# Expert tiles in pairs, a gate product in fewer pieces, and another order of work in the first attention

## The chip, the cores and the metric

The kernel runs on the 8 cores of one Trainium2 chip. The batch of 16 images is split, two images ("element 0" and "element 1") to a core; the cores do not talk to each other. The metric is the device time of the slowest core in microseconds. The profile shows one execution on the slowest core, core 7.

## The reference, cut to what matters

A row-by-row convolutional LSTM over a 16x16 image of 96 channels with a skip product, a group normalisation with a separable mixing map, and then two layers, each an attention and a mixture of experts, on 256 tokens of 96 channels per image:

```
t = t + attention(layernorm(t))      # layer 0: 6 heads of 16, causal; layer 1: likewise, 64-wide blocks of weights
t = t + experts(layernorm(t))

scores = x @ gate_w + gate_b                      # 4 experts
probs  = softmax(scores); masked = top-2 of probs, renormalised
h   = gelu(x @ w1[e] + b1[e])                     # 96 -> 384, every expert for every token
y   = h @ w2[e] + b2[e]                           # 384 -> 96
out = sum over e of masked[e] * y[e]
```

Here "layer 0" and "layer 1" are the indices `l` of the code.

## The kernel before, in words

Every engine runs a program written out by hand, in order; semaphores tie them together. Nothing is planned by a tool, so the order of the lines in each engine's block is the order of the work.

**Splitting.** A product that has to be near to float32 is made of three fp32r products: high weights with high tokens (`xh`), low weights with high tokens, high weights with low tokens (`xl`). ScalarE (ACT) rounds a value to its high part, VectorE (DVE) subtracts to get the low part. The low parts of the weights are made in chunks by `low_part` on DVE, wherever the order of DVE has a place for one.

**PSUM.** Of the eight banks four belong to each element (`own_bank(b, k)`). Bank 0 holds transposed tokens and the gate scores, banks 1 and 2 the hidden tiles of the experts (`HIDDEN`), banks 3 and 0 in turn the outputs of the experts (`Y`). In the attention bank pairs hold the scores of a pair of heads, and banks 1 to 3 the three projections of queries and keys (`project_qk`, one per pair of heads).

**Attention** of one element: three `project_qk`, rounded by ACT (`round_qk`, line 428) and split by DVE (`split_qk`, line 1171); `scores` for each of three pairs of heads, of which DVE takes a maximum per block (`reduce_scores`, line 1177; `make_shift` puts the maxima into a tile that TensorE transposes in `transpose_shift` and ACT copies in `copy_shift`); then `shifted_scores` (the transposed scores with the shift subtracted), `exp` on ACT for six heads, `weighted_values` for two groups of three heads, `copy_pv`, `transpose_pv`, `normalise_heads` on DVE (a reciprocal and two multiplies), `transpose_heads`, `copy_heads`, `project_heads`, and `add_attention` on DVE. In layer 0 the attention of element 0 is woven into that of element 1 by hand (lines 880 to 903 of TensorE, 475 to 485 of ACT, 1287 to 1301 of DVE). Behind it come a normalisation (`norm_stats`, a power on GpSimd called POOL, `norm_apply`), `transpose_tokens`, and the rounding and splitting of tokens. `keep_warm` issues products whose results nobody reads.

**Experts** of one element: four experts of three tiles of 128 hidden columns make 12 tiles. `start_experts` makes hidden tile 0, the gate scores (`project_gates`: for each of two token tiles three products with four columns) and hidden tile 1. Then for each tile `i`: `expert_hidden(i + 2)` (three products of 256 columns), and `expert_out(i)` (two f32 products, each in two passes; at an expert's first tile a product that puts the bias there). ACT's `gelu(i)` stands between the two. Hidden tiles use the two banks in turn, so tile `i + 2` waits for `gelu(i)`; the activated tiles use three buffers, so `gelu(i)` waits for `expert_out(i - 3)`. Between the tiles stand steps of others: in element 0's run the rest of element 1's attention (`transpose_pv` ahead of tile 1, `transpose_heads` ahead of tile 2, `project_heads` ahead of tile 4, `transpose_tokens` ahead of tile 9), and `start_experts` of element 1 ahead of tile 11; in element 1's run of layer 0 the projections and scores of element 0's next attention (tiles 4 to 11).

**Gates** on DVE are a chain of 13 steps, each waiting for the last by a semaphore (`gate_steps`): a maximum and differences from PSUM, a power on POOL, then shares, ranks and weights. `add_expert` adds an expert's output times its gate.

The LSTM and the mixing, about 43 us, are not touched.

## Time and profile before

| what | value |
|---|---|
| median of 3 runs | 144.88 us (144.6 to 150.53) |
| the profiled execution's own time | 144.38 us |
| its span on core 7, first to last instruction | 142.6 us |
| spans of the eight cores | 141.3 to 142.6 us |
| granted TensorE clock, mean of each core | 0.997 to 1.000 |
| attention of layer 0 beside the first projections, core 7 | 49.7 to 67.7 us |
| experts of layer 0, element 0, element 1 | 67.7 to 80.5, 80.5 to 97.3 us |
| attention of layer 1 | 97.3 to 114.8 us |
| experts of layer 1, element 0, element 1 | 114.8 to 127.5, 127.5 to 139.3 us |

How to read it: PE is TensorE's matmuls, PEld its weight loads, which overlap the matmuls; DVE is VectorE, ACT ScalarE, POOL GpSimd. In a timeline a row has the start in us from the span's start, the duration, the engine, the line of the code, the operation with output and inputs, the shape, a count where like instructions are merged, and in brackets the idle time before it with what ended it. The ends of matmuls are modelled, so the distance between two starts tells more than a duration.

### The profile page before, as it was taken

The page shows a single profiled execution, that of the slowest core. Times are in us where ns is not written, and L with a number is a line of the kernel's source. Part 1 is how long each engine was busy: PE and PEld are TensorE (multiplying, and loading weights), DVE is VectorE, ACT ScalarE, POOL GpSimd, SP SyncE. Part 2 cuts the span into 40 slices and gives each one's busy share as a digit, 9 for nine tenths or more (in the row PEclk, how much of TensorE's full clock was granted, in tenths as well). Part 3 has the DMA queues.
Part 4 walks back from the last instruction along what each step waited for, and adds up shares of the span by engine and source line. Part 5 has one row for each costly group of instructions (what it writes and reads, how often), then busy time and mean ns, then how long its engine had stood idle before and what let it go on. Part 6 is the DMA issues. An engine that isn't in the chain of part 4 may idle for free.

```text
span 142.6 us, 3647 instructions; the slowest of 8 cores (141.3 to 142.6 us)
## 1 busy us (share of the span) xinstructions
PE 135.7 (95%) x1425; PEld 112.5 (79%) x1425; DVE 90.2 (63%) x352; ACT 82.0 (57%) x224; POOL 19.9 (14%) x40
## 2 busy tenths in 40 slices
PE   6999999999998999999999999999899999999992
PEld 5677777775665888676899999998667769999991
DVE  3247777857887797594178777796287435844711
ACT  4125667776773658358455556756762757555542
POOL 7812000000023000001401060001000121104000
PEclk9999999999999999999999999999999999999999
DMA  4999970000000000000000000000000000000001
GB/s 119 236 312 315 323 280 15 7 0 5 0 0 0 7 0 0 0 5 0 0 0 5 0 0 2 5 0 2 0 5 0 0 5 0 0 0 5 0 0 55
DMA packets 1632, 6.08 MB, mean 43 GB/s; under 512 B 224, under 2 KB 656, under 8 KB 1360
## 3 DMA queue, kind: packets, MB, share of 16 engines
q1 hardware_dynamic: 1344, 5.58, 13.0%
q10 hardware_dynamic: 272, 0.28, 0.6%
q8 instruction: 11, 0.18, 0.5%
q14 instruction: 5, 0.04, 0.1%
HBM read 5.66 MB, written 0.20 MB: 41 GB/s over the span
## 4 chain that ended last, share of the span: by engine, by line
PE 71%; DVE 18%; ACT 6%; issue 2%; POOL 1%; DVEq 0%
PE psum L537 13%; PE psum L859 11%; PE psum L572 5%; PE psum L840 5%; PE psum L794 4%; PE psum L844 4%; PE psum L841 3%; DVE blk_max L1181 3%; ACT probs_T L450 2%; PE psum L692 2%; PE psum L769 2%; PE psum L785 2%; ACT neg_high L435 2%; PE psum L730 2%; PE psum L554 2%
## 5 line engine op out<-in xcount | busy, mean ns | idle before, releaser
L467 ACT ACTIVATE act_h<-psum,ffn_w 128x256 f32<-128x256 f32 x48 | 22.5, 474 | 17.6 <-PE psum L844 17.2
L537 PE MATMUL psum<-idle 128*128 128x512 f32 (+1 forms) x91 | 29.8, 444 | 1.2 <-DVE idle L981 1.2
L859 PE MATMUL psum<-ffn_w,act_h 128*128 128x96 f32 x192 | 27.9, 271 | 0.0
L859 PEld LDWEIGHTS psum<-ffn_w,act_h 128*128 128x128 f32 x192 | 25.0, 191 | 0.1
L537 PEld LDWEIGHTS psum<-idle 128*128 128x128 f32 x91 | 17.1, 208 | 5.8 <-issue 1.8
L840 PE MATMUL psum<-xh,w_high 128*128 128x256 f32 x48 | 17.3, 361 | 0.3
L329 POOL TENSOR_TENSOR ln_rstd<-ln_var,half_neg 128x2 f32<-128x2 f32 x8 | 5.6, 698 | 59.9 <-DVE ln_var L1153 59.8
L844 PE MATMUL psum<-xl,w_high 128*128 128x256 f32 x48 | 13.8, 289 | 0.0
L841 PE MATMUL psum<-xh,w_low 128*128 128x256 f32 x48 | 13.5, 280 | 0.0
L1181 DVE TENSOR_REDUCE blk_max<-psum 128x6 f32<-128x768 f32 x12 | 11.4, 953 | 3.0 <-PE psum L739 2.8
L572 PEld LDWEIGHTS psum<-hid,lstm_w 112*48 112x48 f32 x240 | 9.3, 124 | 4.4 <-DVE hid L1103 4.4
L435 ACT ACTIVATE neg_high<-psum,const 112x256 fp32r<-112x256 f32 x24 | 9.5, 478 | 4.2 <-PE psum L696 3.7
L450 ACT ACTIVATE probs_T<-psum 128x384 f32<-128x384 f32 x24 | 9.9, 497 | 3.3 <-PE psum L785 3.3
L572 PE MATMUL psum<-hid,lstm_w 112*48 112x32 f32 x240 | 10.9, 211 | 0.4 <-DVE hid L1103 0.3
L1262 DVE SCALAR_TENSOR_TENSOR tok<-psum,gate,tok 128x96 f32<-128x96 f32 x28 | 7.6, 311 | 5.4 <-PE psum L859 5.1
L840 PEld LDWEIGHTS psum<-xh,w_high 128*128 128x128 f32 x48 | 9.2, 191 | 1.6 <-issue 1.5
L1174 DVE TENSOR_TENSOR qk_split<-psum,neg_high 112x512 fp32r<-112x512 f32 x12 | 8.1, 689 | 3.6 <-ACT neg_high L435 3.5
L844 PEld LDWEIGHTS psum<-xl,w_high 128*128 128x128 f32 x48 | 9.0, 188 | 0.4 <-DVE xl L1169 0.3
L841 PEld LDWEIGHTS psum<-xh,w_low 128*128 128x128 f32 x48 | 9.2, 191 | 0.0
L335 POOL TENSOR_TENSOR g_exp<-euler,g_diff 128x8 f32<-128x8 f32 x4 | 6.5, 1636 | 17.6 <-DVE g_diff L1225 17.6
L377 ACT ACTIVATE zero_gf<-psum 112x32 f32<-112x32 f32 x16 | 3.2, 199 | 9.7 <-PE psum L572 6.4
L572 PE MATMUL psum<-hid,ws_mid 112*48 112x32 f32 x120 | 7.8, 209 | 0.0
(180 smaller groups left out, 283.2 us busy)
## 6 DMA issues: line engine op xcount, KB each, us to landing
ffn_w<-in_ffn SPq DMA_DIRECT2D x2, 1544.0 KB, 15.6
att_w<-in_att SPq DMA_DIRECT2D x2, 432.0 KB, 11.3
const<-in_const SPq DMA_DIRECT2D x1, 761.5 KB, 7.8
lstm_w<-in_lstm SPq DMA_DIRECT2D x1, 252.4 KB, 5.0
lstm_w<-in_lstm SPq DMA_DIRECT2D x1, 252.0 KB, 4.1
image<-in_x ACTq DMA_DIRECT2D x1, 192.0 KB, 4.4
out<-out_sb SPq DMA_DIRECT2D x1, 96.0 KB, 1.7
ws_mid<-in_lstm SPq DMA_DIRECT2D x1, 48.0 KB, 5.4
```

The costliest lines, as they stand in the source:

```text
L435: last = nc.scalar.activation(neg_high[:, b, j, a, :], own_bank(b, QK[j])[0:GM, a * T:(a + 1) * T], ACT.Copy, scale=neg)
L450: nc.scalar.activation(probs_T[:, b, h, :], shifted_bank(b, h // 2, h % 2)[:, 0:3 * HALF], ACT.Exp, scale=QK_SCALE[l]).then_inc(exp_done[b ...
L467: nc.scalar.activation(act_h[:, b, i % 3, :], own_bank(b, HIDDEN[i % 2])[:, 0:T], ACT.Gelu, bias=part(ffn_w[l], FFN_AT, "b1")[:, i:i + 1]) ...
L537: mm(bank[at][:, 0:n], idle[:, 0:HALF], idle[:, 0:n], start=True, stop=True)
L572: last = mm(gate_out(r, q)[:, :, 0, :], taps[tap][:, q, :], hid[:, r, :, tap:tap + W], start=False, stop=tap == 2, skip_group_check=True)
L840: mm(out, w1_high[l][:, w], xh[:, cols], start=True, stop=False)
L841: mm(out, w1_low[l][:, w], xh[:, cols], start=False, stop=False)
L844: mm(out, w1_high[l][:, w], xl[:, cols], start=False, stop=True).then_inc(h_mm[b], 1)
L859: last = mm(out[:, t, :], act_h[:, b, i % 3, t * HALF:(t + 1) * HALF], part(ffn_w[l], FFN_AT, "w2")[:, i * C:(i + 1) * C], start=False, st ...
L1174: tt(qk_split[:, b, j, :, :].rearrange("p a t -> p (a t)"), own_bank(b, QK[j])[0:GM, :], neg_high[:, b, j, :, :].rearrange("p a t -> p (a ...
L1181: nc.vector.tensor_reduce(blk_max[:, b, 2 * j:2 * j + 2, :], pair, AX.X, ALU.max).then_inc(s_max[b], 1)
L1262: last = stt((last_tok if final else tok)[:, at, :], out[:, t, :], gate_scalar[:, at, e, :], tok[:, at, :], ALU.mult, ALU.add)
```

## The change

- The gate scores: a tile `gw_split` holds the high and the low gate weights side by side, so that one product of `xh` with eight columns takes the place of two with four. For each token tile two products are left of three. The high and the low results come apart in PSUM, and DVE copies the low one and adds the high one (two more steps, 15 in all). `gw_split` is made in the last chunk of `low_part` by two more small instructions per layer.
- The experts' tiles in pairs: tiles 0 and 1 stay as they are; from tile 2 on both tiles of a pair are made one behind the other into the two halves of one bank, and both `gelu` of the pair wait for the second tile. There are four buffers for activated tiles instead of three.
- In layer 0's attention element 1's third projection (`project_qk(0, 1, 2)`) moves on TensorE from ahead of `project_v` to behind `shifted_scores` of element 0's second pair, its rounding on ACT between the fourth and the fifth `exp`, and its split on DVE behind the `low_part` chunk.
- There too: on TensorE `scores(1, 0)` comes behind `shifted_scores(0, 2)`, `scores(1, 1)` behind `weighted_values(0, 1)`, and `transpose_heads(0)` ahead of `project_v(1)`; on ACT `copy_v` of element 0 comes ahead of `copy_shift`, and `copy_heads` of element 0 ahead of element 1's copies; on DVE `normalise_heads(0)` comes ahead of the third `reduce_scores` of element 1 and its `make_shift`.

```diff
+        gw_split = [sb(f"gw_split{l}", [ROWS, 2, NE], F32R) for l in range(LAYERS)]
-        act_h = sb("act_h", [128, B, 3, T])
+        act_h = sb("act_h", [128, B, 4, T])
...
+        def hidden_out(b, i):
+            at, half = (i, 0) if i < 2 else ((i // 2 - 1) % 2, i % 2)
+            return own_bank(b, HIDDEN[at])[:, half * T:(half + 1) * T]
...
             def gate_powers(l, b):
-                pool.wait_ge(gate_step[b], GATE_STEPS * l + 2)
+                pool.wait_ge(gate_step[b], GATE_STEPS * l + 4)
...
             def gelu(l, b, i):
                 e = NI * l + i
-                act.wait_ge(h_mm[b], e + 1)
-                if e >= 3:
-                    act.wait_ge(y_mm[b], e - 2)
+                act.wait_ge(h_mm[b], e + 1 if i < 2 else NI * l + i // 2 * 2 + 2)
+                if e >= 4:
+                    act.wait_ge(y_mm[b], e - 3)
...
                 if l == 0:
-                    for j in range(NJ):
-                        round_qk(l, 1, j)
+                    round_qk(l, 1, 0)
+                    round_qk(l, 1, 1)
+                    copy_v(l, 0)
                     copy_shift(l, 0)
-                    copy_v(l, 0)
                     for h in range(NH):
                         exp(l, 0, h)
+                        if h == 3:
+                            round_qk(l, 1, 2)
                     copy_pv(l, 0)
+                    copy_heads(l, 0)
                     copy_v(l, 1)
                     copy_shift(l, 1)
-                    copy_heads(l, 0)
...
             def project_gates(l, b):
...
-                    mm(out, xh[:, tokens], w1_high[l][:, gw], start=True, stop=False)
-                    mm(out, xh[:, tokens], w1_low[l][:, gw], start=False, stop=False)
-                    last = mm(out, xl[:, tokens], w1_high[l][:, gw], start=False, stop=True)
+                    mm(out, xh[:, tokens], gw_split[l][:].rearrange("p a e -> p (a e)"), start=True, stop=False,
+                       skip_group_check=True)
+                    last = mm(out[:, 0:NE], xl[:, tokens], gw_split[l][:, 0, :], start=False, stop=True,
+                              skip_group_check=True)
...
             def expert_hidden(l, b, i):
-                if i >= 2:
-                    pe.wait_ge(gelu_done[b], e - 1)
+                pair = i // 2
+                if pair:
+                    pe.wait_ge(gelu_done[b], NI * l + max(2 * pair - 2, pair))
...
                     project_qk(l, 1, 1)
-                    project_qk(l, 1, 2)
                     project_v(l, 0)
                     transpose_shift(l, 0)
                     shifted_scores(l, 0, 0)
                     shifted_scores(l, 0, 1)
+                    project_qk(l, 1, 2)
+                    shifted_scores(l, 0, 2)
                     scores(l, 1, 0)
-                    shifted_scores(l, 0, 2)
                     weighted_values(l, 0, 0)
+                    weighted_values(l, 0, 1)
                     scores(l, 1, 1)
-                    weighted_values(l, 0, 1)
+                    transpose_pv(l, 0)
                     scores(l, 1, 2)
-                    transpose_pv(l, 0)
+                    transpose_heads(l, 0)
                     project_v(l, 1)
                     transpose_shift(l, 1)
-                    transpose_heads(l, 0)
                     shifted_scores(l, 1, 0)
                     project_heads(l, 0)
...
-                    if i + 2 < NI:
+                    if i % 2 == 0 and i + 2 < NI:
                         expert_hidden(l, 0, i + 2)
+                        expert_hidden(l, 0, i + 3)
...
             def low_part(l, which, c):
-                tt(low[:, a:z], whole[:, a:z], high[:, a:z].bitcast(F32), ALU.subtract).then_inc(w_split, 1)
+                ins = tt(low[:, a:z], whole[:, a:z], high[:, a:z].bitcast(F32), ALU.subtract)
+                if which and z == W1G:
+                    gw = slice(NI * HALF, W1G)
+                    copy(gw_split[l][:, 0, :], high[:, gw].bitcast(F32))
+                    ins = tt(gw_split[l][:, 1, :], whole[:, gw], high[:, gw].bitcast(F32), ALU.subtract)
+                ins.then_inc(w_split, 1)
...
                 def differences():
+                    step(copy(score, of_low))
+                    step(tt(score, of_high, score, ALU.add))
...
                     make_shift(l, 0)
-                    for j in range(NJ):
-                        split_qk(l, 1, j)
+                    split_qk(l, 1, 0)
+                    split_qk(l, 1, 1)
                     low_part(0, 1, 3)
+                    split_qk(l, 1, 2)
                     reduce_scores(l, 1, 0)
                     reduce_scores(l, 1, 1)
+                    normalise_heads(l, 0)
                     reduce_scores(l, 1, 2)
                     make_shift(l, 1)
-                    normalise_heads(l, 0)
                     low_part(0, 1, 2)
```

## Rows read from the trace of the kernel before

**Rows 1.** The page, costliest groups: count, busy us, mean ns, idle before, releaser.

```profile
L467 ACT ACTIVATE act_h<-psum,ffn_w 128x256 f32<-128x256 f32 x48 | 22.5, 474 | 17.6 <-PE psum L844 17.2
...
L840 PE MATMUL psum<-xh,w_high 128*128 128x256 f32 x48 | 17.3, 361 | 0.3
...
L841 PE MATMUL psum<-xh,w_low 128*128 128x256 f32 x48 | 13.5, 280 | 0.0
```

**Rows 2.** Busy time by stretch: stretch, length, engines, then granted clock, DMA share, GB/s.

```profile
49.70:67.70 18.00, 17.59 (x188) 13.64 (x187) 13.18 (x32) 11.41 (x26) 0.70 (x1) 1.00 0.00 1
...
127.50:139.30 11.80, 11.80 (x104) 11.62 (x103) 4.72 (x24) 5.70 (x12) 1.64 (x1) 1.00 0.00 1
```

**Rows 3.** Timeline of the weight loads in the last experts: one tile.

```profile
129.53 0.19 PEld L840 LDWEIGHTS psum<-xh,w_high 128*128 128x128 f32 x1
...
130.44 0.19 PEld L840 LDWEIGHTS psum<-xh,w_high 128*128 128x128 f32 x1
```

**Rows 4.** Chain that ended last, end of layer 0's attention: start, us, what.

```profile
62.89 0.61 PE psum L816 x4
...
65.76 1.12 PE psum L537 x4
```

**Rows 5.** Timeline of ACT in layer 0's attention.

```profile
52.34 1.57 ACT L435 ACTIVATE neg_high<-psum,const 112x256 fp32r<-112x256 f32 x4 [1.40 <-PE psum L696]
54.02 0.49 ACT L446 ACTIVATE shift_T<-psum 128x384 fp32r<-128x384 f32 x1
...
55.03 1.64 ACT L450 ACTIVATE probs_T<-psum 128x384 f32<-128x384 f32 x4 [0.30 <-PE psum L785]
56.95 0.87 ACT L450 ACTIVATE probs_T<-psum 128x384 f32<-128x384 f32 x2 [0.28 <-PE psum L785]
```

**Rows 6.** Timeline of PE there.

```profile
53.45 0.53 PE L748 MATMUL psum<-const,shift 128*128 128x128 f32 x3
...
57.66 0.33 PE L730 MATMUL psum<-qk_split 48*128 48x128 f32 x2
...
58.26 0.85 PE L794 MATMUL psum<-probs_T,vals 128*32 128x256 f32 x12
...
62.50 0.39 PE L785 MATMUL psum<-shift_T,neg_sel 64*128 64x384 f32 x2
```

**Rows 7.** Timeline of DVE there.

```profile
52.65 0.16 DVE L1189 TENSOR_TENSOR shift<-blk_max 128x6 f32<-128x6 f32 x1
...
58.37 0.96 DVE L1181 TENSOR_REDUCE blk_max<-psum 128x6 f32<-128x768 f32 x1 [1.24 <-PE psum L739]
59.75 0.96 DVE L1181 TENSOR_REDUCE blk_max<-psum 128x6 f32<-128x768 f32 x1 [0.42 <-PE psum L739]
...
60.90 0.23 DVE L1194 RECIPROCAL den<-psum 128x12 f32<-128x12 f32 x1
61.16 0.42 DVE L1198 TENSOR_TENSOR heads<-psum,den 128x96 f32<-128x96 f32 x2
```

**Rows 8.** Timeline of the weight loads in layer 0's experts.

```profile
68.17 0.19 PEld L826 LDWEIGHTS psum<-w_high,xh 128*128 128x128 f32 x1
...
68.85 0.19 PEld L840 LDWEIGHTS psum<-xh,w_high 128*128 128x128 f32 x1
...
72.52 0.17 PEld L810 LDWEIGHTS psum<-const,heads 128*96 128x96 f32 x2 [0.22 <-DVE heads L1198]
...
81.06 0.19 PEld L844 LDWEIGHTS psum<-xl,w_high 128*128 128x128 f32 x1 [0.25 <-DVE xl L1169]
```

**Rows 9.** Timeline of POOL and DVE beside the gates of element 0.

```profile
69.50 1.64 POOL L335 TENSOR_TENSOR g_exp<-euler,g_diff 128x8 f32<-128x8 f32 x1 [3.89 <-DVE g_diff L1225]
...
71.78 0.23 DVE L1194 RECIPROCAL den<-psum 128x12 f32<-128x12 f32 x1 [2.36 <-PE psum L804]
```

**Rows 10.** Timeline of DVE at the end of layer 0's experts.

```profile
92.11 0.69 DVE L1174 TENSOR_TENSOR qk_split<-psum,neg_high 112x512 fp32r<-112x512 f32 x1 [0.92 <-ACT neg_high L435]
...
95.82 0.96 DVE L1181 TENSOR_REDUCE blk_max<-psum 128x6 f32<-128x768 f32 x1
```

More of the change, by code:

```diff
@@ L180, in build @@
         ones_r = sb("ones_r", [ROWS, HALF], F32R)
-        act_h = sb("act_h", [128, B, 3, T])
+        act_h = sb("act_h", [128, B, 4, T])
         euler = sb("euler", [128, TILES * NE])
+        g_score = sb("g_score", [128, TILES, NE])
         g_max = sb("g_max", [128, TILES])
@@ L235, in build @@
         REFL_PLAN = (None,) * 3 + tuple((j, j + 2) for j in range(0, H, 2)) + (None,) * 5
-        GATE_STEPS = 13
+        GATE_STEPS = 15
         ROUND_ROWS = ((3, 6), (9, 11))
@@ L463, in gelu @@
                 e = NI * l + i
-                act.wait_ge(h_mm[b], e + 1)
-                if e >= 3:
-                    act.wait_ge(y_mm[b], e - 2)
-                nc.scalar.activation(act_h[:, b, i % 3, :], own_bank(b, HIDDEN[i % 2])[:, 0:T], ACT.Gelu,
+                act.wait_ge(h_mm[b], e + 1 if i < 2 else NI * l + i // 2 * 2 + 2)
+                if e >= 4:
+                    act.wait_ge(y_mm[b], e - 3)
+                nc.scalar.activation(act_h[:, b, i % 4, :], hidden_out(b, i), ACT.Gelu,
                                      bias=part(ffn_w[l], FFN_AT, "b1")[:, i:i + 1]).then_inc(gelu_done[b], 1)
@@ L820, in project_gates @@
             def project_gates(l, b):
-                gw = slice(NI * HALF, W1G)
                 pe.wait_ge(xl_done[b], 2 * (l + 1))
@@ L824, in project_gates @@
                     tokens = slice(b * T + t * HALF, b * T + (t + 1) * HALF)
-                    out = own_bank(b, GATE)[:, t * NE:(t + 1) * NE]
-                    mm(out, xh[:, tokens], w1_high[l][:, gw], start=True, stop=False)
-                    mm(out, xh[:, tokens], w1_low[l][:, gw], start=False, stop=False)
-                    last = mm(out, xl[:, tokens], w1_high[l][:, gw], start=False, stop=True)
+                    out = own_bank(b, GATE)[:, 2 * t * NE:2 * (t + 1) * NE]
+                    mm(out, xh[:, tokens], gw_split[l][:].rearrange("p a e -> p (a e)"), start=True, stop=False,
+                       skip_group_check=True)
+                    last = mm(out[:, 0:NE], xl[:, tokens], gw_split[l][:, 0, :], start=False, stop=True,
+                              skip_group_check=True)
                 last.then_inc(gate_mm[b], 1)
@@ L838, in expert_hidden @@
                 w = slice(i * HALF, (i + 1) * HALF)
-                out = own_bank(b, HIDDEN[i % 2])[:, 0:T]
+                out = hidden_out(b, i)
                 mm(out, w1_high[l][:, w], xh[:, cols], start=True, stop=False)
@@ L858, in expert_out @@
                 for t in range(TB):
-                    last = mm(out[:, t, :], act_h[:, b, i % 3, t * HALF:(t + 1) * HALF],
+                    last = mm(out[:, t, :], act_h[:, b, i % 4, t * HALF:(t + 1) * HALF],
                               part(ffn_w[l], FFN_AT, "w2")[:, i * C:(i + 1) * C], start=False, stop=k == NK - 1,
@@ L956, in _ @@
                             project_v(l + 1, 0)
-                    if i + 2 < NI:
+                    if i % 2 == 0 and i + 2 < NI:
                         expert_hidden(l, 1, i + 2)
+                        expert_hidden(l, 1, i + 3)
                     expert_out(l, 1, i)
@@ L1222, in differences @@
                     dve.wait_ge(gate_mm[b], l + 1)
-                    score = own_bank(b, GATE)[:, 0:TB * NE].rearrange("p (t e) -> p t e", e=NE)
+                    of_high, of_low = (own_bank(b, GATE)[:, 0:2 * TB * NE].rearrange("p (t a e) -> p t a e", a=2, e=NE)[
+                        :, :, a, :] for a in range(2))
+                    score = g_score[:, tiles]
+                    step(copy(score, of_low))
+                    step(tt(score, of_high, score, ALU.add))
                     step(nc.vector.tensor_reduce(high, score, AX.X, ALU.max))
```

## The prediction

> **What bounds the kernel now.** I read the page first, then the stretches, then timelines of single engines where the change works. On the page the reader is to see who waits for whom in the experts: before its 48 `gelu` ScalarE was idle for 17.6 us, and 17.2 of that ended with a hidden tile of TensorE [rows 1]. ScalarE waits for TensorE there. The stretches say how full TensorE is: in the last experts its weight loads were busy for 11.62 of 11.80 us, at a granted clock of 1.00, the upper level of 2.4 GHz [rows 2]. The timeline of loads gives the price of one: from one hidden tile to the next lie eight loads (three of the hidden tile, one of the bias, four of the output), and they start 0.91 us apart [rows 3]. That is 0.114 us a load, evenly, or 0.34 us for a hidden tile and 0.46 us for an output. So in the experts a load costs its distance of 0.114 us, and an order that keeps the loads wins only where TensorE stood still.
>
> In layer 0's attention the chain of waits runs through TensorE at its end: `project_heads` of element 0 (62.89), then what stands behind it on that engine, up to the warming products (65.76) ahead of `transpose_tokens` [rows 4]. All of it is in program order, so what delays `project_heads` by a microsecond delays the experts by one.
>
> **The change, part by part.** The sum is made against the profiled execution's own 144.38 us, which is 0.5 us under the median of the runs, 144.88.
>
> *The first attention, step by step.* TensorE gets to `transpose_shift(0)` without the six products of `project_qk(1, 2)`. It was at 53.45 [rows 6]; the shift on VectorE was ready at 52.65 + 0.16 = 52.81 [rows 7]; so it can start 0.59 us sooner, and so can the exps, at 54.44 for 55.03 [rows 5]. Four take 1.64 us, to 56.08. Then comes the moved `round_qk`, two instructions: 1.57 / 4 x 2 = 0.79 us, to 56.87, and two exps of 0.87 us, to 57.74. They ended at 56.95 + 0.87 = 57.82 [rows 5]. The head start is spent on the rounding.
>
> Now `scores(1, 1)`. It stood at 57.66, ahead of `weighted_values(0, 1)` at 58.26, in the gap while that waited for the last exp [rows 6]. Now it stands behind: 57.8 plus about 0.8 for `weighted_values` (row of 0.85, its tail overlapped) makes 58.6, which is 0.94 us later. VectorE's second maximum of element 1 began at 58.37 after 1.24 us of waiting for these scores [rows 7], so it moves too: 59.3 to 60.3. Next comes `normalise_heads(0)`, which took from 60.90 to 61.16 + 0.42 = 61.58, or 0.68 us: now 60.3 to 61.0. The heads are 0.6 us sooner, as the change says. But the third maximum follows only then, at 61.0 instead of 59.75 [rows 7], and the shift of element 1 is ready at about 62.2 instead of 60.9.
>
> Who waits for it: `transpose_shift(1)`, `copy_shift`, and the shift product inside `shifted_scores(1, 0)`, which ran at 62.50 [rows 6]. Behind 62.2 come 0.05 of hand-over, three transposes of 0.53 [rows 6] and a copy of 0.49 [rows 5], with hand-overs 63.4. And `project_heads(0)` stands on TensorE behind that product. The sooner heads wait there, and it goes out 0.9 us later, with everything of [rows 4]. Bounds: -0.3 us, if the heads' transposes were all that held 62.50 back; +1.3, if the whole lateness of the shift comes through. I take **+0.9**, the row of the product that `project_heads` follows.
>
> *Gates.* Two of six loads go in each of four places. They are 0.113 us apart there too: six from 68.17 to 68.85 [rows 8]. Eight loads make **-0.9 us**, on TensorE's own path. One load's busy time in that row is 0.19 us. By the Trainium skill's Perfetto Trace Analysis, Identifying the Most-Contended Engine, TensorE is to be judged by the busy share of its weight loads rather than of its matmuls; taken as the price of a load, that busy time would make the gates worth 8 x 0.19 = 1.5 us, and the sum 144.8. The trace shows these loads overlapping by 0.08 us each, so the distance decides.
>
> VectorE gets two more steps per gate. A small one took 0.16 us [rows 7]; with the semaphore I price one at 0.25, or 0.5 per gate. Behind them wait POOL's power and, in VectorE's order, the next normalisation. The cover is in [rows 9]: the power ended at 71.14, and VectorE, 2.36 us idle, turned first to the heads of element 1 until after 72. If the cover were gone, it would be 4 x 0.5 = 2.0 us. I take 0.
>
> *Pairs.* The loads are the same in number, so the steady run gains nothing. Both `gelu` now wait for the second tile, 0.34 us more. TensorE has the two outputs of the pair before and the two hidden tiles of the next to do, 14 loads or 1.6 us, before it asks for the first; a `gelu` takes 0.47 us [rows 1]. Covered. What the pairs do change is where other work stands among the tiles:
>
> - `transpose_pv(1)` comes behind hidden tiles 2 and 3 and the first output, 0.34 us later, and `transpose_heads(1)` has one hidden tile less ahead of it. TensorE already stood still 0.22 us there, waiting for VectorE's heads [rows 8]; the wait grows by the 0.34. There are two such rows, one per layer: **+0.7 us** (0 to 0.7).
> - `transpose_tokens` ahead of tile 9 and the third expert's output come a hidden tile later. `add_expert` waits for that output and stands ahead of element 1's token split, for which TensorE waits 0.25 us [rows 8]. VectorE's weight splits fill most of it: **+0.1** (0 to 0.34). The rounding on ScalarE, now behind a later `gelu`, has two outputs, 0.9 us, as cover.
> - At the end of layer 0 the third projection comes 0.34 us later. VectorE, idle for 0.92 us before its split at 92.11, then runs without a pause worth the name to the last maximum at 95.82 [rows 10], with two more small instructions of up to 0.17 us for `gw_split` in between. So element 0's shift comes at most 0.6 us later; some of it is slack before TensorE asks. I take **+0.25**, nearer the lower end.
>
> No DMA moves; SP's queue is untouched and POOL's order stays. The fourth activated buffer frees `gelu` of a wait that no row shows.
>
> The sum: 0.9 - 0.9 + 0.7 + 0.1 + 0.25 = +1.05, so 144.38 + 1.05 = **145.4 us**. That is a change inside 2%, about what a measurement of this kernel can tell from none.
>
> **The rivals.**
>
> *The sooner heads come through* (chance 0.15). If the third maximum is not late, because scores and maxima pack more tightly than I worked out, the attention gains 0.3 us instead of losing 0.9: 144.2. For it speaks that TensorE's `transpose_heads` sat right at the start of that chain; against it, that the three maxima, the normalisation and the shift are one queue on VectorE and the scores feeding it come later.
>
> *A hidden tile behind another starts better* (0.10). The first product of a hidden tile shows 361 ns, the second 280 [rows 1]. If the 0.08 us is a real restart behind an output, five fewer in each of four runs save 20 x 0.08 = 1.6 us: 143.8. Against it stand the even loads of [rows 3].
>
> *Slower: the clock falls* (0.04). TensorE's waits in the first attention grow by about 1 us, to a share under the 13.64 of 18.0 that its loads now fill at clock 1.00 [rows 2]. If the chip answered with the lower level, 1.2 GHz, from the later shift (62.2) to the warming products (65.8 + 0.9), some 4.5 us x 0.76 = 3.4 us of work would take twice as long: 148.8, past the 2% bound of 147.3 with six tenths of that. By TensorE: Matmul & The Clock Gate of the Trainium skill, Part 1, an idle engine drops to the half rate and activity releases it; no stretch of [rows 2] shows a drop.
>
> *The pairs feed later than I think* (0.06). If `gelu` of a pair came late for its output in the stretch where ScalarE also rounds three projections, each of three pairs could hold TensorE for the rounding of 0.79 us less its slack, half or so: +1.2, 146.6.
>
> **How the numbers follow.** The forecast has the remaining 0.65. My unknown terms reach from 144.38 - 0.3 - 0.9 = 143.2 to 144.38 + 1.3 - 0.9 + 0.7 + 0.34 + 0.6 = 146.4, without either being likely at its end. The range takes in both faster rivals, the slow feeding and the 0.5 us by which runs differ: 143.7 to 147.0. Left out are the falling clock and the ends of two favourable cases together. Faster by over 2% would need under 141.9, more than both faster rivals added: 0.03. Slower by over 2%: 0.05. Within: 0.92.
>
> **What would show it.** In the changed kernel: exps 4 and 5 of element 0 ending near 57.8; the heads of element 0 normalised about 0.6 us sooner, but the third maximum of element 1 starting near 61.0 and `project_heads(0)` near 63.8. Loads still 0.114 us apart in the experts, four per gate. The wait of `transpose_heads(1)` near 0.55 us in both layers. Experts of layer 0 starting 0.9 us later, those of layer 1 about 1 us. I am wrong if the experts of layer 0 start no later than before, if the loads in pairs lie closer than 0.11 us, or if a stretch shows a clock under 1.00.

## The result, and the profile after

The changed kernel is slower: 149.38 us (median of 4 runs, 147.72 to 165.36) beside 146.39 us for the kernel before (4 runs, 144.6 to 150.53), a ratio of 1.0268 with an interval of 1.0215 to 1.0322. The forecast was 145.4 us and no change; its range ended at 147.0. Medians and ranges are of all runs; ratios leave out slow ones, in which one die as a whole lags the other at a lower granted clock or the time lies well above the kernel's fastest, and where the record has no ratio the median stands alone.

The profiled execution of the changed kernel took 149.2 us. Its spans by core say at once where to look: seven cores needed 142.5 to 143.0 us and one needed 147.4, with a lower mean clock. The time is that of the slowest core. In what follows a core has fallen when its mean clock is under 0.985.

```profile
core 0: 143.0 us, clock 0.999
...
core 3: 147.4 us, clock 0.965
```

The page's clock row for that core, in 40 slices of 3.7 us, has one dip, and the busy time of its microseconds (columns as in [rows 2]) shows the edges.

```profile
PEclk9999999999999999955799999999999999999999
```

```profile
58.00:67.50 9.50, 8.89 (x78) 7.16 (x72) 6.10 (x18) 3.07 (x8) 0.50 (x1) 0.71 0.01 2
...
60.00:61.00 1.00, 0.60 (x9) 0.46 (x9) 0.97 (x5) 0.00 (x0) 0.00 (x0) 1.00 0.00 0
61.00:62.00 1.00, 1.00 (x8) 0.89 (x8) 0.97 (x4) 0.38 (x1) 0.00 (x0) 0.99 0.06 16
62.00:63.00 1.00, 0.89 (x6) 0.55 (x5) 1.00 (x5) 0.33 (x1) 0.00 (x0) 0.50 0.00 0
...
71.00:72.00 1.00, 1.00 (x5) 0.72 (x4) 0.00 (x0) 0.00 (x0) 0.00 (x0) 0.50 0.00 0
72.00:73.00 1.00, 0.97 (x5) 0.53 (x4) 0.83 (x2) 0.00 (x0) 0.00 (x0) 0.89 0.00 0
```

From 62 to 72 us TensorE was granted 0.50, the level of 1.2 GHz, where the kernel before held 1.00 through its attention [rows 2]. TensorE was busy nearly all the time there and got less done. A microsecond ahead of the fall, from 60 to 61, it was busy for only 0.60 us. In the kernel before (core 7) the same microsecond was full, and neither of the two transposes of this place had a wait:

```profile
60.00:61.00 1.00, 0.99 (x10) 0.87 (x9) 0.96 (x4) 0.00 (x0) 0.00 (x0) 1.00 0.07 16
```

```profile
61.04 0.55 PE L748 MATMUL psum<-const,shift 128*128 128x128 f32 x3
61.64 0.42 PE L810 MATMUL psum<-const,heads 128*96 128x128 f32 x2
```

TensorE's timeline in the changed kernel, on core 3 and on one that did not fall (core 0), says what it waited for.

Core 3, TensorE, 60.9 to 63:

```profile
60.99 0.43 PE L819 MATMUL psum<-const,heads 128*96 128x128 f32 x2 [0.40 <-DVE heads L1215]
...
62.13 0.90 PE L757 MATMUL psum<-const,shift 128*128 128x128 f32 x3
```

Core 0, the same instructions and `project_heads(0)` (L825):

```profile
60.74 0.42 PE L819 MATMUL psum<-const,heads 128*96 128x128 f32 x2 [0.40 <-DVE heads L1215]
...
61.88 0.55 PE L757 MATMUL psum<-const,shift 128*128 128x128 f32 x3
...
63.38 0.69 PE L825 MATMUL psum<-att_w,heads_T 97*128 97x96 f32 x4
```

The wait of 0.40 us for the heads is new, and it is there on all eight cores. Behind it one core runs its three transposes in 0.90 us and the other in 0.55. So TensorE stands still for 0.4 us on every core, and the low level costs core 3 another 4.5 us: 147.4 less 142.9, the median span of the cores that kept their clock.

The rest of the change came out close to its sum. ScalarE and VectorE on core 3, before the fall:

```profile
54.59 1.64 ACT L457 ACTIVATE probs_T<-psum 128x384 f32<-128x384 f32 x4 [0.53 <-PE psum L794]
56.12 0.84 ACT L442 ACTIVATE neg_high<-psum,const 112x256 fp32r<-112x256 f32 x2
56.94 0.87 ACT L457 ACTIVATE probs_T<-psum 128x384 f32<-128x384 f32 x2
```

```profile
59.38 0.96 DVE L1198 TENSOR_REDUCE blk_max<-psum 128x6 f32<-128x768 f32 x1 [0.83 <-PE psum L748]
...
60.51 0.42 DVE L1215 TENSOR_TENSOR heads<-psum,den 128x96 f32<-128x96 f32 x2
60.85 0.95 DVE L1198 TENSOR_REDUCE blk_max<-psum 128x6 f32<-128x768 f32 x1
...
61.91 0.16 DVE L1206 TENSOR_TENSOR shift<-blk_max 128x6 f32<-128x6 f32 x1
```

The exps start 0.44 us sooner than in [rows 5] and end at 57.81, where they ended before. The second maximum of element 1 starts at 59.38 for 58.37 in [rows 7], the heads end 0.65 us sooner, the third maximum starts 1.1 us later, and the shift is ready at 62.07 instead of about 60.9. These times are of different cores: where the stage begins, core 3 here stood 0.13 us later than core 7 of the kernel before, and core 0 0.14 us earlier, so single distances are good to about that. Weight loads of the gates and of the heads' transposes in the first experts (core 0), which answer to [rows 8]:

```profile
68.74 0.19 PEld L834 LDWEIGHTS psum<-gw_split,xh 128*128 128x128 f32 x1
...
69.19 0.19 PEld L850 LDWEIGHTS psum<-xh,w_high 128*128 128x128 f32 x1
...
73.24 0.17 PEld L819 LDWEIGHTS psum<-const,heads 128*96 128x96 f32 x2 [0.57 <-DVE heads L1215]
```

Four gate loads in 0.45 us, where six took 0.68; and a wait of 0.57 where 0.22 was.

### The profile page after: what moved, and what is told of

Its sections match the earlier page's. It is cut to its first block, busy times and chain, and to the rows that moved or that the text cites. A ratio compares the mean times of both kernels' runs of the same rounds, so it can differ in the third digit from the quotient of the medians.

```text
span 147.4 us, 3641 instructions; the slowest of 8 cores (142.5 to 147.4 us)
## 1 busy us (share of the span) xinstructions
PE 139.4 (95%) x1417; PEld 114.9 (78%) x1417; DVE 91.8 (62%) x364; ACT 80.2 (54%) x224; POOL 19.9 (13%) x40
## 4 chain that ended last, share of the span: by engine, by line
PE 75%; DVE 15%; ACT 4%; issue 2%; POOL 1%; DVEq 0%
PE psum L546 13%; PE psum L869 13%; PE psum L850 5%; PE psum L803 5%; PE psum L581 5%; PE psum L854 4%; PE psum L851 4%; DVE blk_max L1198 3%; PE psum L701 2%; PE psum L794 2%; PE psum L778 2%; PE psum L825 2%; PE psum L787 2%; ACT neg_high L442 2%; PE psum L563 1%
## 5 line engine op out<-in xcount | busy, mean ns | idle before, releaser
L546 PE MATMUL psum<-idle 128*128 128x512 f32 (+1 forms) x91 | 31.0, 460 | 1.2 <-DVE idle L993 1.2
L474 ACT ACTIVATE act_h<-psum,ffn_w 128x256 f32<-128x256 f32 x48 | 20.8, 471 | 18.8 <-PE psum L854 18.4
L869 PE MATMUL psum<-ffn_w,act_h 128*128 128x96 f32 x192 | 26.6, 272 | 0.0
L869 PEld LDWEIGHTS psum<-ffn_w,act_h 128*128 128x128 f32 x192 | 24.3, 191 | 0.1
L546 PEld LDWEIGHTS psum<-idle 128*128 128x128 f32 x91 | 18.0, 218 | 6.1 <-issue 2.0
L850 PE MATMUL psum<-xh,w_high 128*128 128x256 f32 x48 | 15.8, 329 | 0.2
```

The lines of the kernel that those rows point to most:

```text
L474: nc.scalar.activation(act_h[:, b, i % 4, :], hidden_out(b, i), ACT.Gelu, bias=part(ffn_w[l], FFN_AT, "b1")[:, i:i + 1]).then_inc(gelu_don ...
L546: mm(bank[at][:, 0:n], idle[:, 0:HALF], idle[:, 0:n], start=True, stop=True)
L850: mm(out, w1_high[l][:, w], xh[:, cols], start=True, stop=False)
L869: last = mm(out[:, t, :], act_h[:, b, i % 4, t * HALF:(t + 1) * HALF], part(ffn_w[l], FFN_AT, "w2")[:, i * C:(i + 1) * C], start=False, st ...
```

## The experiments

Two questions were open: what lets the clock fall, and what each part is worth on cores that keep it. Theory A says that TensorE's new waits in layer 0's attention let the level fall. Rival B puts the fall down to the experts or the gates, rival C to the chip, with any kernel.

**One part at a time.** The first run has only the new attention order, the second only the experts (pairs and gates) with the attention as it was, the third the whole change with three products that nobody reads, and the fourth only the gates. All four stand beside one set of runs of the kernel before (median 144.78).

The edit of the first is the attention's part of the change's diff, ScalarE's, TensorE's and VectorE's order in layer 0; of TensorE's:

```
-                    project_qk(l, 1, 2)
                     project_v(l, 0)
...
                     shifted_scores(l, 0, 1)
+                    project_qk(l, 1, 2)
...
                     scores(l, 1, 2)
+                    transpose_heads(l, 0)
                     project_v(l, 1)
                     transpose_shift(l, 1)
-                    transpose_heads(l, 0)
```

> Only the new order of layer 0's attention; experts and gates as before. Theory A (waits in the new order let the granted clock of TensorE fall at about 62 us of the span, on some cores): 148 to 150 us, ratio 1.02 to 1.035, one or more cores at a mean clock near 0.965 with a span 4 to 5 us over the others, the undisturbed cores 0.7 us longer than before. Theory B (the fall comes from the experts or the gates): no core under 0.99, 145.5 us, ratio 1.005. Theory C (the fall is the chip's and comes with any kernel): falls as often in the runs of before on the same chip.

Measured: 148.53 us (7 runs, 148.02 to 149.4). In every one of the seven, one to five cores fell. A core that fell there (core 7, 146.2 us at 0.975), first the wait, then its microseconds:

```profile
61.04 0.42 PE L812 MATMUL psum<-const,heads 128*96 128x128 f32 x2 [0.40 <-DVE heads L1200]
```

```profile
61.00:62.00 1.00, 0.96 (x8) 0.90 (x8) 0.97 (x3) 0.38 (x1) 0.00 (x0) 1.00 0.00 0
62.00:63.00 1.00, 0.89 (x6) 0.52 (x7) 1.00 (x5) 0.44 (x2) 0.00 (x0) 0.73 0.08 16
...
64.00:69.00 5.00, 5.00 (x35) 3.77 (x36) 1.76 (x8) 2.63 (x7) 0.70 (x1) 0.50 0.00 0
69.00:70.00 1.00, 1.00 (x12) 0.57 (x7) 0.00 (x0) 1.00 (x1) 0.00 (x0) 0.86 0.00 0
```

The same 0.40 us, and the low level behind it, here for some 6.5 us. The attention order alone makes the loss, so B is out; and of the 184 cores of the kernel before beside it none fell by this measure, so C doesn't make it either.

The second:

```
-                    if i + 2 < NI:
+                    if i % 2 == 0 and i + 2 < NI:
                         expert_hidden(l, 0, i + 2)
+                        expert_hidden(l, 0, i + 3)
...
+                    mm(out, xh[:, tokens], gw_split[l][:].rearrange("p a e -> p (a e)"), start=True, stop=False,
```

> Only the pairs and the shorter gate products; layer 0's attention in the order of before. Theory A: no fall near 62 us; by the sum of the prediction pairs +1.05 and gates -0.9, so 145.0 us, ratio 0.998 to 1.006. Theory B: falls as in the changed kernel, 148 us or more. Theory C: falls as often as in the runs of before.

Measured: 144.79 us, ratio 1.002 (0.9998 to 1.0043), no core under 0.99 in its 12 runs. Pairs and gates together change nothing that matters.

The third, the changed kernel with three products of `keep_warm` ahead of the heads' transposes (the wait of 0.40 us) and of the shift's (where 0.1 us is left: 61.78 to 61.88 on core 0):

```
                     scores(l, 1, 2)
+                    keep_warm(TOK, 2)
                     transpose_heads(l, 0)
                     project_v(l, 1)
+                    keep_warm(TOK, 1)
                     transpose_shift(l, 1)
```

> The changed kernel with three products more that nobody reads, two ahead of the heads' transposes and one ahead of the shift's transposes of element 1, into a bank that is free there. They stand in TensorE's waits (0.40 us at 60.74, 0.2 us at 61.88). Theory A: the clock stays at 1.00 on all cores, all spans near 143 us, time 145.4 us, ratio 1.003 to 1.010. Theories B and C: the falls stay, 148 to 150 us.

Measured: 145.39 us, ratio 1.0044 (1.0028 to 1.0061); no core fell in 6 runs. Core 0, TensorE, then its microseconds:

```profile
61.34 0.74 PE L546 MATMUL psum<-idle 128*128 128x512 f32 x2
61.92 0.38 PE L819 MATMUL psum<-const,heads 128*96 128x128 f32 x2
```

```profile
60.00:61.00 1.00, 0.90 (x12) 0.64 (x12) 0.80 (x1) 0.20 (x1) 0.00 (x0) 1.00 0.00 0
61.00:62.00 1.00, 1.00 (x11) 0.76 (x10) 0.96 (x5) 0.00 (x0) 0.00 (x0) 1.00 0.00 0
```

The heads come no sooner, but the row in front of L819 has lost its wait to two products, the clock stays at 1.00, and some 4 us are back. What is left, 0.6 us, is the change without the fall.

The fourth, the gates' part of the diff alone:

```
-                    mm(out, xh[:, tokens], w1_high[l][:, gw], start=True, stop=False)
-                    mm(out, xh[:, tokens], w1_low[l][:, gw], start=False, stop=False)
+                    mm(out, xh[:, tokens], gw_split[l][:].rearrange("p a e -> p (a e)"), start=True, stop=False,
```

> Only the gates in fewer products. By the prediction's term 8 loads x 0.113 us = -0.9 us on the path; at the end of layer 0 the two small instructions for the split gate weights may give back up to 0.3: 143.8 to 144.1 us, ratio 0.993 to 0.996. If the two added steps on VectorE were on the path (the cover gone) it would be up to +1.1 us, ratio 1.007.

Measured: 143.93 us, ratio 0.9936 (0.9904 to 0.9968), or -0.93 us. This part is a gain by itself.

**Which half of the attention order, and whether the order matters at all.** The next four stand beside a kernel before of 144.52 us. The first keeps the later third projection and puts element 0's heads back where they were; the second leaves the projection where it was and moves the heads. The `+` lines show where the moved instructions stand.

```
# third projection moved only: TensorE
                     project_v(l, 1)
                     transpose_shift(l, 1)
+                    transpose_heads(l, 0)
# third projection moved only: VectorE
                     reduce_scores(l, 1, 2)
                     make_shift(l, 1)
+                    normalise_heads(l, 0)
```

> The kernel before with one half of the new attention order: element 1's third projection behind element 0's exps, and element 0's heads normalised, transposed and copied where they were before (behind element 1's shift). Theory A1 (the heads' sooner place makes the wait of 0.40 us ahead of transpose_heads, and that wait is what lets the clock fall): no core falls, TensorE has no wait of 0.4 us at 60 to 61, and the time is that of before plus at most 0.6 us (145 to 145.6). Theory A2 (the later third projection makes element 1's scores, maxima and shift late, and TensorE waits for them wherever the heads stand): waits of 0.5 us and more ahead of transpose_shift, cores at 0.96 to 0.98, and 147.5 to 149 us, as the whole new order gave (148.53).

```
# heads sooner only: TensorE
                     transpose_pv(l, 0)
+                    transpose_heads(l, 0)
                     project_v(l, 1)
# heads sooner only: VectorE
                     reduce_scores(l, 1, 1)
+                    normalise_heads(l, 0)
                     reduce_scores(l, 1, 2)
```

> The kernel before with the other half: element 0's heads normalised ahead of element 1's third maximum, transposed ahead of element 1's values and copied ahead of them, with the third projection where it was. Theory A1: the wait ahead of transpose_heads is there, cores fall to 0.96 to 0.98 and the time is 147.5 to 149 us. Theory A2: element 1's scores are as early as before, TensorE has little to wait for, no core falls, and the time is 144.2 to 145.2 us.

Measured: 149.87 us (149.47 to 150.24) and 149.86 us (149.03 to 150.59), cores fallen in all 4 runs of each. So both of these theories miss: each expected one half to be clean, and neither is. The rows say why. With the projection moved and the heads back, the wait stands ahead of element 1's shift instead (core 0, TensorE, then its microseconds):

```profile
61.78 0.90 PE L750 MATMUL psum<-const,shift 128*128 128x128 f32 x3 [0.53 <-DVE shift L1191]
```

```profile
61.00:62.00 1.00, 0.47 (x4) 0.34 (x4) 0.93 (x5) 0.33 (x1) 0.00 (x0) 0.80 0.08 16
62.00:63.00 1.00, 1.00 (x5) 0.59 (x4) 1.00 (x4) 0.28 (x1) 0.00 (x0) 0.50 0.00 0
```

With the heads moved and the projection back, `scores(1, 2)` is no longer between the two transposes of the heads to cover VectorE's normalisation, and the wait doubles (core 1, one that kept its clock; TensorE):

```profile
60.78 0.42 PE L810 MATMUL psum<-const,heads 128*96 128x128 f32 x2 [0.78 <-DVE heads L1198]
```

What both have in common is a wait of TensorE at the same place for something of VectorE's. The next pair makes such a wait without any of the change: the order is that of before, and VectorE takes element 1's third maximum twice.

```
                     reduce_scores(l, 1, 1)
+                    spare_scores(l, 1, 2)     # the same maximum, into a tile nobody reads
                     reduce_scores(l, 1, 2)
                     make_shift(l, 1)
```

> The kernel before with its own order, and one maximum of element 1 (the third, 0.95 us on VectorE) taken twice, the first into a tile that nobody reads, so that shift, heads and all behind them come about 0.95 us later. TensorE then waits some 0.8 to 1.0 us at 61 to 62, where before it waited about 0.1. Theory A (a wait of TensorE at this place lets the granted clock fall, whatever made it): in most runs some core shows 0.5 at 62 to 70, and the time is 148 to 150 us: 0.95 for the delay and 2.5 to 4 for the clock. Rival B (something else in the new order does it, such as its products or what runs beside them): every core at 1.00, and 145.3 to 145.9 us, the delay alone.

Measured: 148.66 us, ratio 1.0276 (1.023 to 1.0322); cores fell in all 4 runs, all eight in the profiled one. Core 3, TensorE, then its microseconds:

```profile
61.68 0.55 PE L749 MATMUL psum<-const,shift 128*128 128x128 f32 x3 [0.91 <-DVE shift L1196]
```

```profile
61.00:62.00 1.00, 0.32 (x3) 0.31 (x3) 0.93 (x6) 0.13 (x1) 0.00 (x0) 1.00 0.00 0
62.00:63.00 1.00, 0.95 (x7) 0.37 (x4) 1.00 (x4) 0.52 (x2) 0.00 (x0) 0.56 0.00 0
```

And the same kernel with the wait filled:

```
                     project_v(l, 1)
+                    keep_warm(TOK, 3)
                     transpose_shift(l, 1)
```

> The same, with three products of 512 columns that nobody reads (0.37 us each in the filled kernel's trace, so about 1.1 in all) ahead of transpose_shift of element 1, where the wait would be. Theory A: no core falls, and 145.4 to 146.2 us, so 2.5 to 4 us less than without them. Rival B: the same time as without them or up to 0.3 more.

Measured: 146.5 us, ratio 1.0105 (1.0046 to 1.0164), no core fallen in 4 runs. Core 7, TensorE:

```profile
61.42 0.93 PE L538 MATMUL psum<-idle 128*128 128x512 f32 x3
62.49 0.55 PE L749 MATMUL psum<-const,shift 128*128 128x128 f32 x3
```

The median is a little over the 145.4 to 146.2 expected (two of its four runs took 147.0 and 148.57 with every core above 0.99, and I have no cause for these), but 2.2 us came back and every fall went. Theory A stands: a wait at this place is enough, whatever makes it, and products in its place prevent the fall. Whether they do so by ending the wait or by the work they add, these runs can't tell apart. On all 19 fallen cores whose traces were kept the level falls close to the wait: by half-microsecond stretches, from 0.2 us before its end to 3.0 us behind it. Over all runs, by the wait ahead of the named instruction on TensorE ("no row": the profile shows no wait there):

| kernel | wait, us | cores fallen, of those recorded |
|---|---|---|
| before (beside the experiments) | no row | 0 of 400 |
| after | 0.40, heads | 11 of 32 |
| attention order alone | 0.40, heads | 21 of 56 |
| third projection moved only | 0.53, shift | 18 of 32 |
| heads sooner only | 0.78, heads | 14 of 32 |
| shift made later | 0.91, shift | 20 of 32 |
| after, filled | none | 0 of 48 |
| shift made later, filled | none | 0 of 32 |
| attention as before, six experiments | no row | 1 of 368 |

Two limits to the first row. Two of its 400 cores stood at 0.985 and 0.988, with spans of 145.2 and 144.8 us, so a smaller dip comes without this wait too, now and then; no trace of them was kept. And of the first four runs of the kernel before, which are not in the table, two took 147.9 and 150.53 us; the clocks of their cores are not on record.

With a third or more of the cores falling, one of eight nearly always does, and the program's time is its time: 23 of 23 runs of the five kernels with a wait had a fallen core.

**What the pairs cost.** The last four experiments ran on another chip than those above. The first is the pairs alone.

```
-                    if i + 2 < NI:
+                    if i % 2 == 0 and i + 2 < NI:
                         expert_hidden(l, 0, i + 2)
+                        expert_hidden(l, 0, i + 3)
```

> The pairs of tiles alone, gates and attention as before. The prediction's terms for them are 0.7 for the two waits for element 1's heads, 0.1 for xl and the third tile and 0.25 at the end of layer 0, together +1.05 us; the difference of the two runs with and without them (144.79 and 143.93, ratios 1.002 and 0.9936) says +1.2. Theory P (the pairs cost about 1 us): ratio 1.006 to 1.010. Rival Q (the pairs cost about nothing and the gates' saving is lost where both stand together): ratio 0.998 to 1.003.

Measured: 145.25 us, ratio 1.0059 (1.0044 to 1.0075), or +0.85 us beside 144.46. P holds, at the low end of its figures; the two runs of the first set, with pairs and without, differ by 1.2 us. Core 0's weight loads show the wait of the forecast:

```profile
72.12 0.17 PEld L814 LDWEIGHTS psum<-const,heads 128*96 128x96 f32 x2 [0.57 <-DVE heads L1205]
```

Next, gates, with pairs in element 1's experts alone, and then gates with pairs in both, but the heads' transposes behind tiles 4 and 5:

```
# pairs in element 1 alone: element 0
-                    if i % 2 == 0 and i + 2 < NI:
+                    if i + 2 < NI:
                         expert_hidden(l, 0, i + 2)
-                        expert_hidden(l, 0, i + 3)
```

> The gates in four products, and pairs of tiles in element 1's experts alone (element 0's tiles one by one, as before). Theory P1 (the pairs' cost is that of element 0's experts, among which element 1's heads are transposed: 0.35 us more of a wait in each layer): the cost goes down to 0.0 to 0.35 us over the gates alone, a ratio of 0.993 to 0.996. Rival P2 (it lies in the pairs themselves, in both elements alike): half of 1.2 us stays, a ratio near 0.998.

```
-                    if i == 2:
-                        transpose_heads(l, 1)
                     if i % 2 == 0 and i + 2 < NI:
                         expert_hidden(l, 0, i + 2)
                         expert_hidden(l, 0, i + 3)
+                    if i == 2:
+                        transpose_heads(l, 1)
```

> Gates and pairs in both elements, and element 1's heads transposed behind the third pair's first products (tiles 4 and 5) instead of ahead of them, so that some 0.9 us of products stand where TensorE waited 0.57. Theory P1: the wait ahead of transpose_heads goes below 0.1 us in both layers, and the ratio comes down from 1.002 to 0.994 to 0.998. Rival P2: the wait goes and the ratio stays at 1.000 to 1.003, as the tiles behind it were not what the end waited for, or ScalarE's copy of the heads, now later, holds up the gelu behind it.

Measured: 143.6 us, ratio 0.9943 (0.9923 to 0.9962), and 143.49 us, ratio 0.9931 (0.9917 to 0.9946). Both are where the gates alone were (0.9936), as P1 says: pairs in element 1, where no heads wait among them, cost nothing that the interval shows. In the second the row (core 0) has no wait any more:

```profile
72.72 0.23 PEld L816 LDWEIGHTS psum<-const,heads 128*96 128x96 f32 x2
```

That points to a version for use: gates in four products, tiles one by one, and the heads' transposes behind tile 4's first products, for the wait of 0.22 us of [rows 8]. It is also what the filled pairs have to be compared with, as the gates alone still have that wait.

```
-                    if i == 2:
-                        transpose_heads(l, 1)
                     if i + 2 < NI:
                         expert_hidden(l, 0, i + 2)
+                    if i == 2:
+                        transpose_heads(l, 1)
```

> A version for use: the gates in four products, tiles one by one as before, and element 1's heads transposed behind tile 4's first products instead of ahead of them, so that the wait of 0.22 us ahead of transpose_heads in each layer is filled. Theory P1 (a wait there costs its length): two waits of 0.22 us less than the gates alone (ratio 0.9936), so a ratio near 0.9906 and some 143.1 us. Rival: the tiles behind, or VectorE's x low for the gates, wait for the heads' later copy and give it back: 0.992 to 0.995.

Measured: 143.2 us (6 runs, 142.92 to 143.49), ratio 0.9894 (0.9846 to 0.9941), beside a kernel before of 144.47. It beats both kernels, and its row (core 7) is without a wait too:

```profile
72.07 0.23 PEld L812 LDWEIGHTS psum<-const,heads 128*96 128x96 f32 x2
```

The rival's 0.992 to 0.995 is not quite outside the interval. With the wait filled in both, the pairs are 0.29 us slower by the medians (143.49 and 143.2), though the intervals overlap. TensorE's wait for element 1's x low is longer with them; first with pairs, then without (core 0, matmuls):

```profile
81.19 0.39 PE L851 MATMUL psum<-xl,w_high 128*128 128x256 f32 x1 [0.64 <-DVE xl L1183]
```

```profile
80.56 0.39 PE L846 MATMUL psum<-xl,w_high 128*128 128x256 f32 x1 [0.27 <-DVE xl L1176]
```

## Why the prediction was wrong

**The step that failed is the clock.** The sum prices every term at 1.00 and has none for a fall; the fall stood beside it as a rival with a chance of 0.04, and the range left it out. In the runs 11 of 32 cores fell, at least one in every run, at 2.8 or 4.5 us each. The rival "Slower: the clock falls" had the right mechanism, the place, nearly the start (62.2 forecast, 62.0 on core 3) and a price in the right size: 3.4 us forecast; 147.4 or 145.7 (medians of the changed kernel's cores at 0.965 and at about 0.975) less 142.9 (median of those that kept the clock), so 4.5 or 2.8 measured. Its 148.8 us is 0.6 under the measured time, in part by luck: the sum under it is 0.45 us too high, the price lies between the two measured ones, and the waits that it put at about 1 us came to one of 0.40. Two things in the reasoning for so small a chance were weak.

The first is the evidence against it. I held the clock of 1.00 in [rows 2] against a fall. That is the clock of a stretch in which TensorE did not have the wait that the change makes, and the rival itself had just said that it would grow. A row of a stretch without the wait says nothing on what the chip does with one; it could not carry a chance of 0.04. Nor did I ask whether the eight cores would act alike. They run the same rows and the slowest counts, so a chance of a third on one core is nearly a certainty for the program.

The second is that I priced the new waits only as lateness. The forecast had the heads 0.6 us sooner and `project_heads(0)` and what stands behind it 0.9 later; I worked out when things would be ready and did not list when TensorE would stand still: between `scores(1, 2)` and `transpose_heads(0)`, 0.40 us, because VectorE's heads follow a second maximum that had itself become a microsecond late. Layer 1's attention, whose order the change brings to layer 0 in part, has `project_v(1)` between these two, and a product of `keep_warm` between the heads' transposes and the shift's; the prediction did not ask what they cover, and no run here took them out or tried `project_v(1)` in layer 0's wait.

By the Trainium skill, TensorE: Matmul & The Clock Gate, Part 1, the throttled level is the default and activity releases it. The runs agree at this place: the rows fall to 0.50 behind a wait, and products that nobody reads, put there, keep 1.00. The same part of the Trainium skill says that the chip's watch runs freely and does not start with the kernel; that cores with the same rows differ would fit, but no run here shows it.

**The sum, on cores that kept the clock.** There the change costs 0.6 us where the sum has 1.05. Their median span is 142.9 us in the changed kernel and 142.3 in the first set of runs of the kernel before.

- Attention, +0.9: the attention order alone has 142.9 on its unfallen cores, so +0.6. The chain was as forecast (exps at 57.81 for 57.8, third maximum at 60.85 for 61.0, shift at 62.07 for 62.2). The term is 0.3 too large, partly because I let each instruction of VectorE start at the end of the one before, while the rows after overlap by 0.05 to 0.1 us each. `project_heads(0)` stands at 63.38 on core 0, for 63.8 forecast.
- The sooner heads: 0.65 us for 0.6. They gave nothing, as the sum had it.
- Gates, -0.9: measured -0.93 alone. The distance of 0.113 us, and not the busy time of 0.19 which made 1.5, is the price of a load here. The two more steps of VectorE cost nothing that the end shows.
- Pairs, +0.7 + 0.1 + 0.25: measured +0.85 alone and +1.2 as the difference of two runs. The wait forecast at 0.55 us was 0.57. What lies beyond the heads' wait, 0.35 in the sum, is some 0.3 us by the medians with the wait filled; the wait for x low that one of the terms stands for grew from 0.25 us to 0.45 on the loads' row of the pairs alone (80.87, core 0). How it divides between the two terms stays open.
- Of the faster rivals, "a hidden tile behind another starts better" is out: pairs alone cost 0.85 us, and with the heads' wait filled they are no faster than single tiles (0.9931 and 0.9894). "The sooner heads come through" is out with +0.6. "The pairs feed later" is out with 1.002 for pairs and gates.

The range failed with the chance: its upper end of 147.0 took in slow feeding and left out the one case that came.

## What to carry to other kernels

Before moving work between engines, list where TensorE will stand still in the new order, not only when things end; a wait of under half a microsecond cost ten times its length here at one place, and nothing beyond itself at others, and one falling core of eight was enough. So the rows of the clock are to be read on every core. Where such a wait can't be avoided, put useful products in its place (the heads' transposes moved behind a tile), or products that nobody reads. Try the parts of a change one by one: here one part gained 0.9 us, one cost about as much and only some 0.3 us once its wait was filled, and one lost more than all the rest could give.

## What had not been expected of the hardware

- A wait of 0.40 us, between stretches in which TensorE was busy, was enough for the level to fall on 32 of 88 recorded cores (the changed kernel and the attention order alone), for some 6.5 us (2.8 to 3.0 us lost) or some 10 us (4.4 to 4.5 us lost). All eight cores of a run showed the same wait; which of them fell changed from run to run.
- The length of a wait does not decide it. In the experts of the changed kernel TensorE waits 0.40 us for the heads too, in both layers, and its microsecond is as empty (core 0, matmuls, then the microsecond):

```profile
73.24 0.42 PE L819 MATMUL psum<-const,heads 128*96 128x128 f32 x2 [0.40 <-DVE heads L1215]
...
120.53 0.42 PE L819 MATMUL psum<-const,heads 128*96 128x128 f32 x2 [0.40 <-DVE heads L1215]
```

```profile
120.00:121.00 1.00, 0.60 (x6) 0.47 (x5) 0.86 (x7) 0.01 (x1) 0.00 (x0) 1.00 0.00 0
```

The level stayed at 1.00 there; no core of the 12 runs of pairs and gates and the 5 of pairs alone, which have the same waits, fell, and neither did one in the 5 runs of the kernel with the wait of 0.64 us for x low shown above. The kernel before has a wait of 0.38 us ahead of a transpose of tokens at 100.53 (core 7), in a microsecond in which TensorE is busy for 0.62, at 1.00 as well. What makes the place in the attention different stays open.
- One core in a run now and then took about 20 us more at a clock of 1.00 (163.9 us on one core in the profiled run of the filled kernel, others 142.7 to 144.0), in the kernel before as well. In that trace the 20 us lie ahead of the attention: ScalarE's first copy of values (line 448) there starts at 73.79 on that core and at 54.01 on core 0, and the two stay as far apart to the end. The cause stays open; such runs are why some highest times here are near 165. The one fallen core of the table's last row may be of this kind (162.1 us, but at 0.850, gates alone).
